# Inverse row products and transforms in pairs, with two banks more for the transforms

## The chip, the cores and the metric

The kernel runs on one Trainium2 chip, on all 8 of its cores. Each core works through six images, one after the other, with no exchange between cores. The time is that of one execution on the device in microseconds, taken on the slowest core; 808.47 us is the median of three runs (807.98 to 809.03).

The engines are named as in the profile: PE (TensorE, the matrix products; PEld is its load of weights), DVE (VectorE), ACT (ScalarE), POOL (GpSimd), and SP (SyncE), which issues the DMAs.

## The reference

Two blocks follow each other, both with a residual. The first one is a spectral mixer on 16 images of 32 x 32 pixels and 384 channels:

```python
h = jnp.einsum('bhwc,cm->bhwm', gn(x), w_pw1)            # first product, 384 -> 768 channels
h = star_scale * jnp.maximum(h, 0.0) ** 2 + star_bias
f = jnp.fft.rfft2(h, axes=(1, 2), norm='ortho')          # transform, 32 x 17 frequencies
o1 = relu(complex product of f with w1, in 8 blocks of 96 channels)
o2 = softshrink(complex product of o1 with w2)
y = jnp.fft.irfft2(o2, s=(H, W), axes=(1, 2), norm='ortho') + h
x = x + jnp.einsum('bhwm,mc->bhwc', y, w_pw2)            # last product, 768 -> 384, and the residual
```

The second block is a small mixture of convolutions on the normalised result; four of a core's six images serve only its gate. The change touches only the first block.

## The kernel before

**An image on PE.** The first product is cut into 16 tiles of 128 pixels by 384 channels: tiles 0 to 7 make the lower half of the hidden channels, tiles 8 to 15 the upper half (`pw1`, L583 to L602; two banks, 0 and 1, in turn). Each tile is nine matmuls in split precision. ACT takes a tile out of its bank with a relu (L981), squares the odd ones itself (L984), and POOL squares the even ones (L1600). When two tiles are squared, DVE makes their sum and difference in place, the row sums (`fold_rows`, L1143 and L1145).

The transform of the hidden channels goes in six channel tiles (numbered 0 to 5) with two parities each. One transform (`transform`, L622 to L631) is four matmuls of the hidden values against a table into two banks (`col_bank`, banks 4 and 5). ACT copies one bank (`fold_copy`, L1001), DVE adds and subtracts it with the other (`fold`, L1153 and L1155), and the finish puts the parts into the spectrum: DVE does it for the even parity (`fold_even`, by L481 to L485 and L1166), POOL for the odd one (`fold_odd`, the same L481 to L485). A transform waits until the fold before has emptied its banks. Tiles 0 to 2 need the row sums of the lower half, tiles 3 to 5 those of the upper half, the last of them included.

The spectrum then goes through the two layers of the mixer in eight units (`layer1_x`, L648; `layer1_y`, L658; `layer2_x`, L678 and after). The transforms of tiles 3 to 5 stand between the first units: that of tile 3 with even parity comes after unit 0 of the first layer and before unit 1. Then comes the last product (L711 to L713).

**The tail of the image before.** The end of an image is done beside the start of the next one. Its columns come back from memory by DMA, and six inverse row products (`inverse_rows`, L794 to L806, four matmuls into one bank each) turn them into pixels, to which DVE adds the input (`residual`, L1215). The banks of these products come from `tail_bank`, four banks (2, 3, 6, 7) in turn, so a product waits for the residual four places before it. The statistics of the result (`bn_x1`, L1220) follow on DVE.

**The order.** Each engine runs a program written out by hand, in order; semaphores hold an engine until what it needs is there. In the upper half of the first product of images 1 to 5 (tiles 8 to 13) a tile of PE is followed by one inverse row product of the image before and one transform:

```python
for n in range(NT, 2 * NT):
    pw1(b, n)
    if tail and n - NT < 2 * KC:
        inverse_rows(b - 1, n - NT)
    for group in groups_beside(b, n):
        transform(b, *group)
```

DVE follows the same loop: fold, finish of an even parity, residual, and after every second tile the row sums. In image 0 there is no image before; the transforms start two tiles later, beside tiles 10 to 15.

## Time and profile before

| | |
|---|---|
| median of three runs | 808.47 us |
| profiled execution, its own time | 805.82 us |
| its span on the slowest core | 803.7 us (the cores: 801.9 to 803.9) |
| PE busy | 761.9 us, 95% |
| PEld busy | 651.4 us, 81% |
| DVE busy | 579.5 us, 72% |
| POOL busy | 347.6 us, 43% |
| ACT busy | 332.8 us, 41% |
| mean granted clock of PE, by core | 0.990 to 0.996 |

A busy time counts the instructions that run, not those that wait. Matmuls overlap their neighbours in the pipeline, so their times in a timeline are longer than the distance from start to start; the distance tells what one costs. In a timeline, "x8" joins eight entries of one line; the four float32 matmuls of a transform or of a row product stand in it as eight. In brackets is how long the engine stood idle before, and for whom. The clock is the granted share of the full 2.4 GHz.

### The profile page before, as it was taken

Reading aid. Unit: us, or ns where it says so; the run is one execution under the profiler, and the core shown is the slowest. Engines: PE = TensorE matmul, PEld = TensorE weight load, DVE = VectorE, ACT = ScalarE, POOL = GpSimd, SP = SyncE. Lnnn points to the kernel's source line nnn. Section 1 sums busy time; section 2 is a strip of 40 time slices with the busy share of each in tenths; the row PEclk is TensorE's granted clock in tenths of the full one; section 3 lists DMA queues with packets and bytes.
Section 4 is the critical chain, followed back from the end, with each engine's and each line's share of the span. In section 5 each row is a group of like instructions: output and inputs, shape, how many; then the busy total and the mean of one; then the engine's idle time right before and its main releaser. Section 6 shows DMA issues by size and latency. Waiting matters only on the chain.

```text
span 803.7 us, 13379 instructions; the slowest of 8 cores (801.9 to 803.9 us)
## 1 busy us (share of the span) xinstructions
PE 761.9 (95%) x4846; PEld 651.4 (81%) x4846; DVE 579.5 (72%) x1419; ACT 332.8 (41%) x677; POOL 347.6 (43%) x504
## 2 busy tenths in 40 slices
PE   1989999999999999999999999999999999999986
PEld 0977679898779898779898779898779898778953
DVE  5678777468988468978468978468987578974455
ACT  2455442434452434452434452434452434453212
POOL 1238645036555036555036555037555036555000
PEclk9999999999999999999999999999999999999988
DMA  8431100520300430300520300520300420120004
GB/s 236 62 113 44 36 1 22 170 73 15 104 19 22 158 85 15 102 20 23 173 70 15 103 20 22 169 74 15 104 18 22 166 77 15 25 97 22 8 0 157
DMA packets 31668, 54.16 MB, mean 67 GB/s; under 512 B 9812, under 2 KB 21268, under 8 KB 31476
## 3 DMA queue, kind: packets, MB, share of 16 engines
q1 hardware_dynamic: 31604, 53.31, 22.5%
q8 instruction: 40, 0.66, 0.3%
q14 instruction: 24, 0.20, 0.1%
HBM read 32.25 MB, written 11.01 MB: 54 GB/s over the span
## 4 chain that ended last, share of the span: by engine, by line
PE 72%; DVE 14%; issue 6%; DMA 3%; ACT 2%; SPq 1%; POOL 1%; DVEq 0%; POOLq 0%; ACTq 0%
PE bank L648 8%; PE bank L628 7%; PE bank L711 5%; PE bank L713 5%; PE bank L712 5%; PE bank L691 5%; PE bank L658 4%; PE bank L599 4%; PE bank L601 4%; PE bank L600 4%; PE bank L804 3%; PE bank L764 3%; PE bank L678 3%; DVE mix_soft L1182 2%; PE bank L680 2%
## 5 line engine op out<-in xcount | busy, mean ns | idle before, releaser
L1615 POOL TENSOR_TENSOR mid_lo<-mid,mid_hi 128x288 fp32r<-128x288 f32 (+1 forms) x144 | 111.7, 779 | 116.5 <-ACT mid_hi L1016 113.3
L1600 POOL TENSOR_TENSOR hid<-hid 128x384 f32<-128x384 f32 x48 | 43.9, 915 | 228.8 <-ACT hid L981 228.8
L1622 POOL TENSOR_TENSOR mix_lo<-mix_soft,mix_hi 128x512 fp32r<-128x512 f32 x72 | 91.9, 1307 | 27.7 <-ACT mix_hi L1027 27.7
L711 PE MATMUL bank<-w_pw_hi,mix_hi 128*128 128x384 f32 x288 | 99.2, 344 | 0.0
L648 PE MATMUL bank<-spec,w 96*128 96x288 f32 (+1 forms) x384 | 98.4, 399 | 0.0
L713 PE MATMUL bank<-w_pw_hi,mix_lo 128*128 128x384 f32 x288 | 96.8, 336 | 0.0
L712 PE MATMUL bank<-w_pw_lo,mix_hi 128*128 128x384 f32 x288 | 96.7, 336 | 0.0
L599 PE MATMUL bank<-w_pw_hi,xn_hi 128*128 128x384 f32 x264 | 93.2, 353 | 0.0
L601 PE MATMUL bank<-w_pw_hi,xn_lo 128*128 128x384 f32 x264 | 88.7, 336 | 0.0
L600 PE MATMUL bank<-w_pw_lo,xn_hi 128*128 128x384 f32 x264 | 88.6, 336 | 0.0
L628 PE MATMUL bank<-tab,hid 128*128 128x136 f32 x576 | 82.0, 285 | 5.1 <-DVE mix L1155 5.1
L628 PEld LDWEIGHTS bank<-tab,hid 128*128 128x128 f32 x576 | 72.2, 190 | 15.3 <-issue 10.3
L981 ACT ACTIVATE hid<-bank 128x384 f32<-128x384 f32 x96 | 46.8, 490 | 88.3 <-PE bank L601 82.1
L648 PEld LDWEIGHTS bank<-spec,w 96*128 96x128 f32 x384 | 69.3, 189 | 15.7 <-issue 4.4
L1014 ACT ACTIVATE mid<-bank,bias1x 128x288 f32<-128x288 f32 (+1 forms) x96 | 46.8, 488 | 82.2 <-PE bank L648 82.2
L1182 DVE SCALAR_TENSOR_TENSOR mix_soft<-bank,below_at,mix_soft 96x288 f32<-96x288 f32 (+1 forms) x144 | 71.6, 497 | 5.1
L1143 DVE TENSOR_TENSOR hid<-hid 128x384 f32<-128x384 f32 x48 | 27.6, 575 | 63.2 <-ACT hid L984 63.1
L1178 DVE SCALAR_TENSOR_TENSOR mix_soft<-bank,bias,spec 96x288 f32<-96x288 f32 (+1 forms) x144 | 70.1, 487 | 2.0 <-PE bank L691 2.0
L678 PE MATMUL bank<-mid_hi,w2x_hi 128*96 128x288 f32 (+1 forms) x192 | 59.5, 310 | 5.0 <-DVE mix_soft L1182 2.7
L1016 ACT ACTIVATE mid_hi<-mid 128x288 fp32r<-128x288 f32 (+1 forms) x144 | 62.0, 431 | 4.6
L1001 ACT ACTIVATE mix<-bank 128x272 f32<-128x272 f32 x72 | 28.7, 398 | 76.5 <-PE bank L628 76.4
L1027 ACT ACTIVATE mix_hi<-mix_soft 128x512 fp32r<-128x512 f32 x72 | 40.0, 618 | 47.0 <-DVE mix_soft L1196 45.0
(182 smaller groups left out, 1661.8 us busy)
## 6 DMA issues: line engine op xcount, KB each, us to landing
xin<-in_x SPq DMA_DIRECT2D x33, 512.0 KB, 6.3
by_row<-mix SPq DMA_DIRECT2D x40, 192.0 KB, 5.0
spec<-by_row SPq DMA_DIRECT2D x40, 192.0 KB, 3.9
spec<-spec SPq DMA_DIRECT2D x36, 136.0 KB, 2.3
mix_soft<-spec SPq DMA_DIRECT2D x36, 72.0 KB, 2.0
mix_soft<-spec SPq DMA_DIRECT2D x36, 64.0 KB, 2.0
x_last<-in_x SPq DMA_DIRECT2D x3, 512.0 KB, 6.6
out<-xin SPq DMA_DIRECT2D x6, 256.0 KB, 2.5
```

Source lines behind the costliest of these rows:

```text
L599: mm(o, hi, w_pw1_hi[:, k, cols], start=(k == 0), stop=False)
L600: mm(o, hi, w_pw1_lo[:, k, cols], start=False, stop=False)
L601: i = mm(o, xn_lo[:, k, t], w_pw1_hi[:, k, cols], start=False, stop=(k == KC - 1))
L628: i = mm(col_bank[t // 2][:, t % 2 * 2 * NFOLD:(t % 2 + 1) * 2 * NFOLD], hid_m[m][:, 2 * t + 1 - parity, j * P:(j + 1) * P], fold_table_sb ...
L648: t = mm(o, w1_of[r][:, kb, 0:P], spec[:, slot(kb), r, lo:hi], start=(r == 0), stop=(r == 1))
L678: mm(o, w2x_hi[:, kb, cols], upper, start=True, stop=False)
L711: mm(o, hi, w_pw2_hi[:, k, :], start=(k == 0), stop=False)
L712: mm(o, hi, w_pw2_lo[:, k, :], start=False, stop=False)
L713: t = mm(o, lo, w_pw2_hi[:, k, :], start=False, stop=(k == 2 * HT - 1))
L1182: v.scalar_tensor_tensor(into, z, below_at[:, kb, part:part + 1], into, ALU.min, ALU.add).then_inc(soft_sb, 1)
L1615: g.tensor_tensor(mid_lo[at_], mid[at_], mid_hi[u // 4][at_], ALU.subtract).then_inc(mid_lo_sb, 1)
L1622: g.tensor_tensor(kept_of(mix_lo[tile], half), kept_of(mix_soft[tile], half), kept_of(mix_hi[:, tile], half), ALU.subtract).then_inc(mix_s ...
```

## The change

In the upper half, the row products and transforms no longer follow every tile. They come in pairs behind every second tile (9, 11 and 13 in images 1 to 5; 11, 13 and 15 in image 0): two inverse row products, then the two parities of one channel tile. For tiles 0 to 2 the odd parity has two banks of its own, banks 6 and 7 (`columns_bank`), so a transform waits for the fold two places before it instead of the one before. Banks 6 and 7 belonged to the row products, which in images 1 to 5 now have banks 2 and 3 alone (`pixel_bank`) and wait for the residual two places before. The last image's own tail, after all else, keeps its four banks. Layer 1, which uses banks 6 and 7 next, waits for all six folds where it had waited for all residuals. ACT and DVE follow the new order; POOL's order comes out as it was.

```diff
-        front_bank, l2_bank, col_bank, l1_bank, small_bank = bank[0:2], bank[0:4] + bank[5:6], bank[4:6], bank[6:8], bank[4]
+        front_bank, l2_bank, l1_bank, small_bank = bank[0:2], bank[0:4] + bank[5:6], bank[6:8], bank[4]
...
-        def groups_beside(b, n):
-
-            g = n - NT - (0 if b else 2)
-            return [divmod(g, 2)] if 0 <= g < 2 * HT else []
+        def pair_beside(b, n):
+
+            i = (n - NT) // 2 - (b == 0)
+            return [i] if n % 2 and 0 <= i < HT else []
+
+        def columns_bank(tile, parity):
+
+            return bank[6:8] if tile < HT and parity else bank[4:6]
+
+        def pixel_bank(b, n):
+            return bank[2 + n % 2] if b < NI - 1 else tail_of("pixels", n)
...
-                ge(pe, fold_sb, 4 * HT * b + 2 * tile + parity)
+                ge(pe, fold_sb, 4 * HT * b + 2 * tile + parity - (tile < HT))
+                if (b, tile, parity) == (0, 0, 1):
+                    pe.wait_ge(stencil_step, E)
...
-                elif b > 0:
-                    pe.wait_ge(x1_ready, 2 * KC * b)
+                else:
+                    pe.wait_ge(fold_sb, 4 * HT * b + 2 * HT)
...
-                if n >= 4:
-                    pe.wait_ge(x1_ready, 2 * KC * b + n - 3)
+                banks = 2 if b < NI - 1 else 4
+                if n >= banks:
+                    pe.wait_ge(x1_ready, 2 * KC * b + n + 1 - banks)
...
-                    if tail and n - NT < 2 * KC:
-                        inverse_rows(b - 1, n - NT)
-                    for group in groups_beside(b, n):
-                        transform(b, *group)
+                    for i in pair_beside(b, n):
+                        for half in range(2) if tail else ():
+                            inverse_rows(b - 1, 2 * i + half)
+                        for parity in range(2):
+                            transform(b, i, parity)
...
-                    for tile, parity in groups_beside(b, n):
-                        fold(b, tile, parity)
-                        if parity == 0:
-                            fold_even(b, tile)
-                    if tail and n - NT < 2 * KC:
-                        residual(b - 1, n - NT)
+                    for i in pair_beside(b, n):
+                        for parity in range(2):
+                            fold(b, i, parity)
+                        fold_even(b, i)
+                        for half in range(2) if tail else ():
+                            residual(b - 1, 2 * i + half)
```

On PE, before, this stands behind tiles 10 and 11 of image 1 (L599 to L601 are the first product, L804 the row products, L628 the transforms):

```order
L804 MATMUL bank2<-tab,spec 128x128 x4
L628 MATMUL bank4<-tab,hid0 128x136 [waits fold_sb,hid_ready]
L628 MATMUL bank4<-tab,hid0 128x136
L628 MATMUL bank5<-tab,hid0 128x136 x2
L599 MATMUL bank1<-w_pw1_hi,xn_hi 128x384 [waits relu_sb]
...
L804 MATMUL bank3<-tab,spec 128x128 x4
L628 MATMUL bank4<-tab,hid0 128x136 [waits fold_sb,hid_ready]
```

A tile of the first product separates the two row products, and neither of them waits for a residual. In the changed kernel this stands on PE behind tile 11 of image 1 (L814 are the row products, L637 the transforms, L606 the first product):

```order
L814 MATMUL bank2<-tab,spec 128x128 [waits x1_ready]
L814 MATMUL bank2<-tab,spec 128x128 x3
L814 MATMUL bank3<-tab,spec 128x128 [waits x1_ready]
L814 MATMUL bank3<-tab,spec 128x128 x3
L637 MATMUL bank4<-tab,hid0 128x136 [waits fold_sb,hid_ready]
L637 MATMUL bank4<-tab,hid0 128x136
L637 MATMUL bank5<-tab,hid0 128x136 x2
L637 MATMUL bank6<-tab,hid0 128x136 [waits fold_sb,hid_ready]
L637 MATMUL bank6<-tab,hid0 128x136
L637 MATMUL bank7<-tab,hid0 128x136 x2
L606 MATMUL bank0<-w_pw1_hi,xn_hi 128x384 [waits relu_sb]
```

Both row products now stand together and each waits for a residual (`x1_ready`), and the second transform has moved up behind the first, into other banks.

On DVE, before, the work of the same two rounds of image 1 is this (L1153 and L1155 are a fold, L481 to L1166 the even finish, L1215 a residual, L1143 and L1145 row sums):

```order
L1153 TENSOR_TENSOR mix<-bank4,mix 128x272 [waits copy_sb]
L1155 TENSOR_TENSOR mix<-bank4,mix 128x272 [waits fold_step]
L481 TENSOR_TENSOR spec<-mix 128x34x4 [waits fold_sb]
...
L1166 TENSOR_SCALAR spec<-spec,small 128x1 [waits dc_step]
L1215 TENSOR_TENSOR xin<-bank2,xin 128x512 [waits pix_ps]
L1153 TENSOR_TENSOR mix<-bank4,mix 128x272 [waits copy_sb]
L1155 TENSOR_TENSOR mix<-bank4,mix 128x272 [waits fold_step]
L1215 TENSOR_TENSOR xin<-bank3,xin 128x512 [waits pix_ps]
L1143 TENSOR_TENSOR hid1<-hid1 128x384 [waits square_act_sb,square_sb]
L1145 SCALAR_TENSOR_TENSOR hid1<-hid1 128x384 [waits sum_sb]
```

The first residual follows the first fold and the finish. In the changed kernel DVE has this behind tile 11 of image 1 (L1165 and L1167 the folds, L488 to L1178 the finish, L1227 the residuals, L1155 and L1157 the row sums):

```order
L1165 TENSOR_TENSOR mix<-bank4,mix 128x272 [waits copy_sb]
L1167 TENSOR_TENSOR mix<-bank4,mix 128x272 [waits fold_step]
L1165 TENSOR_TENSOR mix<-bank6,mix 128x272 [waits copy_sb]
L1167 TENSOR_TENSOR mix<-bank6,mix 128x272 [waits fold_step]
L488 TENSOR_TENSOR spec<-mix 128x34x4 [waits fold_sb]
...
L1178 TENSOR_SCALAR spec<-spec,small 128x1 [waits dc_step]
L1227 TENSOR_TENSOR xin<-bank2,xin 128x512 [waits pix_ps]
L1227 TENSOR_TENSOR xin<-bank3,xin 128x512 [waits pix_ps]
L1155 TENSOR_TENSOR hid1<-hid1 128x384 [waits square_act_sb,square_sb]
L1157 SCALAR_TENSOR_TENSOR hid1<-hid1 128x384 [waits sum_sb]
```

Both folds and the finish now come ahead of both residuals, and the row sums still follow the second residual.

## Rows read from the trace of the kernel before

**Rows 1.** The page, part 1: busy time, share of the span, instructions.

```profile
PE 761.9 (95%) x4846; PEld 651.4 (81%) x4846; DVE 579.5 (72%) x1419; ACT 332.8 (41%) x677; POOL 347.6 (43%) x504
```

**Rows 2.** Windows: stretch, length, busy time (instructions) by engine, clock, DMA.

```profile
165.94:286.20 120.26, 119.12 (x777) 104.08 (x777) 89.37 (x223) 51.98 (x107) 56.35 (x82) 1.00 0.22 67
173.00:187.00 14.00, 14.00 (x105) 14.00 (x104) 12.57 (x32) 4.98 (x11) 7.06 (x14) 1.00 0.10 22
...
53.00:57.00 4.00, 1.67 (x11) 1.38 (x9) 1.30 (x4) 3.50 (x6) 1.62 (x3) 1.00 0.37 83
```

**Rows 3.** Timeline of PE, image 1: start, length, engine, line, operation, count.

```profile
165.94 1.05 PE L804 MATMUL bank<-tab,spec 128*128 128x128 f32 x8
...
169.53 1.05 PE L804 MATMUL bank<-tab,spec 128*128 128x128 f32 x8
170.42 1.09 PE L628 MATMUL bank<-tab,hid 128*128 128x136 f32 x8
171.26 0.42 PE L599 MATMUL bank<-w_pw_hi,xn_hi 128*128 128x384 f32 x1
...
172.91 1.05 PE L804 MATMUL bank<-tab,spec 128*128 128x128 f32 x8
```

**Rows 4.** Timeline of PE, image 1, last tile and start of the layers.

```profile
186.78 0.34 PE L601 MATMUL bank<-w_pw_hi,xn_lo 128*128 128x384 f32 x1
...
187.82 0.34 PE L601 MATMUL bank<-w_pw_hi,xn_lo 128*128 128x384 f32 x1
187.99 2.10 PE L648 MATMUL bank<-spec,w 96*128 96x288 f32 x8
...
191.14 1.19 PE L628 MATMUL bank<-tab,hid 128*128 128x136 f32 x8
```

**Rows 5.** Timeline of DVE, image 1, two rounds of the upper half.

```profile
169.61 0.51 DVE L481 TENSOR_TENSOR spec<-mix 128x136 f32<-128x136 f32 x2
...
170.84 0.68 DVE L1215 TENSOR_TENSOR xin<-bank,xin 128x512 f32<-128x512 f32 x1
172.04 0.44 DVE L1153 TENSOR_TENSOR mix<-bank,mix 128x272 f32<-128x272 f32 x1 [0.51 <-ACT mix L1001]
172.51 0.44 DVE L1155 TENSOR_TENSOR mix<-bank,mix 128x272 f32<-128x272 f32 x1
172.87 0.68 DVE L1215 TENSOR_TENSOR xin<-bank,xin 128x512 f32<-128x512 f32 x1
173.47 0.55 DVE L1143 TENSOR_TENSOR hid<-hid 128x384 f32<-128x384 f32 x1
174.05 1.06 DVE L1145 SCALAR_TENSOR_TENSOR hid<-hid 128x384 f32<-128x384 f32 x1
```

**Rows 6.** Timeline of ACT, the same rounds: a copy and a relu.

```profile
171.61 0.40 ACT L1001 ACTIVATE mix<-bank 128x272 f32<-128x272 f32 x1 [0.83 <-PE bank L628]
173.11 0.49 ACT L981 ACTIVATE hid<-bank 128x384 f32<-128x384 f32 x1 [1.10 <-PE bank L601]
```

**Rows 7.** Timeline of PE, image 0: the transforms that waited.

```profile
43.55 1.17 PE L628 MATMUL bank<-tab,hid 128*128 128x136 f32 x8 [1.08 <-DVE mix L1155]
...
56.69 1.17 PE L628 MATMUL bank<-tab,hid 128*128 128x136 f32 x8 [2.33 <-DVE mix L1155]
```

**Rows 8.** Timeline of DVE, image 0: the fold that released the second.

```profile
56.10 0.44 DVE L1155 TENSOR_TENSOR mix<-bank,mix 128x272 f32<-128x272 f32 x1
```

**Rows 9.** Timeline of POOL, image 1: two squares.

```profile
166.77 0.83 POOL L1600 TENSOR_TENSOR hid<-hid 128x384 f32<-128x384 f32 x1 [2.32 <-ACT hid L981]
173.68 1.03 POOL L1600 TENSOR_TENSOR hid<-hid 128x384 f32<-128x384 f32 x1 [6.08 <-ACT hid L981]
```

**Rows 10.** Timeline of DVE, last residual and last row sums, images 1 and 5.

```profile
186.39 0.68 DVE L1215 TENSOR_TENSOR xin<-bank,xin 128x512 f32<-128x512 f32 x1
...
190.43 0.57 DVE L1145 SCALAR_TENSOR_TENSOR hid<-hid 128x384 f32<-128x384 f32 x1
...
672.69 0.57 DVE L1145 SCALAR_TENSOR_TENSOR hid<-hid 128x384 f32<-128x384 f32 x1
```

More of the change, by code:

```diff
@@ L625, in transform @@
                 pe.wait_ge(hid_ready, NT * b + RT * (m + 1))
-                ge(pe, fold_sb, 4 * HT * b + 2 * tile + parity)
+                ge(pe, fold_sb, 4 * HT * b + 2 * tile + parity - (tile < HT))
+                if (b, tile, parity) == (0, 0, 1):
+                    pe.wait_ge(stencil_step, E)
                 for t in range(RT):
-                    i = mm(col_bank[t // 2][:, t % 2 * 2 * NFOLD:(t % 2 + 1) * 2 * NFOLD],
+                    i = mm(columns_bank(tile, parity)[t // 2][:, t % 2 * 2 * NFOLD:(t % 2 + 1) * 2 * NFOLD],
                            hid_m[m][:, 2 * t + 1 - parity, j * P:(j + 1) * P],
@@ L800, in inverse_rows @@
                     pe.wait_ge(back_sb[1], NT // 2)
-                if n >= 4:
-                    pe.wait_ge(x1_ready, 2 * KC * b + n - 3)
+                banks = 2 if b < NI - 1 else 4
+                if n >= banks:
+                    pe.wait_ge(x1_ready, 2 * KC * b + n + 1 - banks)
                 for j in range(4):
-                    i = mm(tail_of("pixels", n)[:, j * P:(j + 1) * P], regrouped[4 * half + j][:, k * P:(k + 1) * P],
+                    i = mm(pixel_bank(b, n)[:, j * P:(j + 1) * P], regrouped[4 * half + j][:, k * P:(k + 1) * P],
                            table("row_inv"), start=True, stop=True)
@@ L1000, in fold_copy @@
                 act.wait_ge(spec_ps, 4 * HT * b + g + 1)
-                fn(folds[g % (2 * HT)][:, 2:4, :], col_bank[1][:, 0:2 * 2 * NFOLD].rearrange("p (a n) -> p a n", a=2),
+                fn(folds[g % (2 * HT)][:, 2:4, :], columns_bank(tile, parity)[1][:, 0:2 * 2 * NFOLD].rearrange("p (a n) -> p a n", a=2),
                    ACT.Copy).then_inc(copy_sb, 1)
@@ L1082, in iteration @@
                     relu(b, n)
-                    for group in groups_beside(b, n):
-                        fold_copy(b, *group)
+                    for i in pair_beside(b, n):
+                        for parity in range(2):
+                            fold_copy(b, i, parity)
                     if not tail and n == NT + 5:
@@ L1149, in fold @@
                 g = 2 * tile + parity
-                first = col_bank[0][:, 0:2 * 2 * NFOLD].rearrange("p (a n) -> p a n", a=2)
+                first = columns_bank(tile, parity)[0][:, 0:2 * 2 * NFOLD].rearrange("p (a n) -> p a n", a=2)
                 to, done = folds[g % (2 * HT)], 4 * HT * b + g + 1
@@ L1214, in residual @@
                 at_ = x_of(b)[:, k, by_half(half)]
-                v.tensor_tensor(at_, tail_of("pixels", n)[:, :], at_, ALU.add).then_inc(x1_ready, 1)
+                v.tensor_tensor(at_, pixel_bank(b, n)[:, :], at_, ALU.add).then_inc(x1_ready, 1)
             def bn(src, n, ready, count, done):
@@ L1439, in iteration @@
                         stencils_out()
-                    for tile, parity in groups_beside(b, n):
-                        fold(b, tile, parity)
-                        if parity == 0:
-                            fold_even(b, tile)
-                    if tail and n - NT < 2 * KC:
-                        residual(b - 1, n - NT)
+                    for i in pair_beside(b, n):
+                        for parity in range(2):
+                            fold(b, i, parity)
+                        fold_even(b, i)
+                        for half in range(2) if tail else ():
+                            residual(b - 1, 2 * i + half)
                     if n % 2 == 1 and n < 2 * NT - 1:
@@ L1637, in iteration @@
                 for n in range(NT, 2 * NT):
-                    for tile, parity in groups_beside(b, n - 2):
-                        if parity and tile < HT - 1:
-                            fold_odd(b, tile)
+                    for i in pair_beside(b, n - 2):
+                        if i < HT - 1:
+                            fold_odd(b, i)
                     square(b, n)
```

## The prediction

> **What bounds the kernel now.** I read the page first: PE is busy 95% of the span [rows 1], so what makes PE wait or issue more is paid in full, and what only moves work between the other engines costs nothing. The windows say how much slack PE has where the change acts: in one whole image (from its first inverse row product to that of the next, 120.26 us) PE is busy 119.12 us, and in 14 us of the upper half PE is busy all the time while DVE has 12.57 us of work [rows 2]. DVE is the second engine to watch: it is nearly full there, and PE and DVE pass work to and fro.
>
> Then the timeline of PE: one round of the upper half (one tile of the first product, four inverse row products, one transform) takes 3.38 us, from 169.53 to 172.91 [rows 3]. Nothing waits in it: the row products rotate through four banks, so a product waits for the residual of four rounds before, 13.5 us back.
>
> **What the merging itself is worth.** Two rounds become one double round with the same instructions: two tiles, eight row products, eight transforms. In a round the row products take 0.89 us (169.53 to 170.42), the transform 0.84 us up to the next start, and the tile the remaining 1.65 us [rows 3]. The tile's nine matmuls at 0.173 us (six of them from 186.78 to 187.82 [rows 4]) make 1.56 us. The 0.09 us over is no price for changing the kind of product, since the next start is shown that much early and the transform really takes 0.93 us; 0.89 + 0.93 + 1.56 is 3.38 us, with nothing left. So fewer changes of kind save nothing: a double round is 6.76 us of PE work, as before. One thing is saved: the first round of an image took 3.59 us (165.94 to 169.53), as its transform came up against the row sums of the lower half. The pair starts a tile later and does not: 0.21 us per image.
>
> **The first new wait: the pixel banks.** In images 1 to 5 the row products now have two banks, so the first of a pair waits for the residual of the pair before, and DVE does both folds, the even finish and only then that residual. From the start of one pair's row products, by rows: row products 2 x 0.89 = 1.79; from the first transform's start to ACT's copy 1.19 (170.42 to 171.61); to the fold 0.43 (171.61 to 172.04) [rows 3, 5, 6]; the second fold starts one transform later, 0.93; its second half 0.47 on and the finish 0.36 after that (172.04, 172.51, 172.87); the even finish 1.23 (169.61 to 170.84); the residual 0.68 [rows 5]; and 0.15 until PE goes on (in image 0 DVE ended at 56.10 + 0.44 and PE went on at 56.69 [rows 7, 8]). That is 7.23 us against 6.76 us of PE work: PE stands 0.47 us in front of the second and of the third pair. The transforms and the next product are queued behind the waiting row product, so nothing fills the hole, and the loop does not catch up, since the next pair starts from the late one.
>
> There is a second part. POOL squares a tile 0.57 us after ACT's relu starts (173.11 to 173.68) [rows 6, 9]. Counted from the first copy, that relu comes 1.50 + 0.93 us later and the square at 3.00 us, while the even finish runs from 2.19 to 3.42 us. Where DVE's combining of two SBUF tiles met such a square it took 1.06 us [rows 5], alone 0.57 us at 190.43 [rows 10], and the square itself 1.03 instead of 0.83 us [rows 9]. So the finish may lose 0.49 us. The Trainium skill, "SBUF — State Buffer", section "SBUF: two separate sides", says that VectorE and GpSimd share one pair of ports under an exclusive lock, and that an operation of VectorE with two SBUF inputs is blocked until the other's whole instruction is done; the 1.06 us agrees, and by the rule the loss would come near a whole square each time, the upper end of the sum below. Bounds from rows: nothing (the last adds slip in ahead of the square) to 0.83 us (a whole square). I take 0.49 us, the collision that the trace prices. A pair's wait is 0.47 + 0.49 = 0.96 us, twice per image 1.92 us; bounds 0.94 and 2.60.
>
> The Trainium skill, "Perfetto Trace Analysis", section "Matmuls" under "Optimizing Tensor Performance", advises that independent groups of matmuls rotate through different banks, so that the evacuation of one overlaps the next group. It speaks against this part: the transforms go from one pair of banks to two, where PE had no wait to lose in images 1 to 5, and the row products from four banks to two.
>
> **The second new wait: the row sums before the fourth transform.** The transform of tile 3 needs the last row sums of the image. Before, DVE's chain from its last residual to them took 4.61 us (186.39 to 190.43 + 0.57): residual, sums of the tile before, two statistics, last sums [rows 10]. PE wanted them at 191.14, 3.15 us after the first layer's start at 187.99 [rows 4], and they were there at 191.00. Now the last two residuals stand at the end of the third pair. Counted from that pair's row products: the next to last ends at 7.23 - 0.15 = 7.08, so the last starts at 7.08 - 0.68 + 0.60 (172.87 to 173.47 [rows 5]) = 7.00, and the row sums end at 11.61. PE needs them after 1.79 + 1.85 (two transforms) + 3.12 (two tiles) + 3.15 = 9.91. With the hand-over PE waits 1.85 us. A late finish of the third pair can add up to 0.83 us, but the square that delays it then no longer delays the sums: I take 1.95 us, bounds 1.85 and 2.68. Queued behind this transform on PE are the second unit of the first layer and all that follows.
>
> **What costs nothing, or gives a little.** The first layer's wait for the residuals goes, and its new one for the third tile's folds is met: they end 5.25 us after the pair's row products, the layer starts at 6.76. POOL's order does not change. ACT copies twice in a row, which ends before the next relu is due (4.3 against 5.4 us). SP's queue is not touched; its loads follow DVE's statistics, late by as much as everything else. In image 0 there are no row products; PE's waits of 1.08 and 2.33 us before two transforms [rows 7] go, but the first layer now waits for the third tile's last fold behind the same work of ACT, which lies at most 1.08 us earlier, by the first of the two. Between nothing and 1.08 us gained; I take 0.5.
>
> **Sum.** Images 1 to 5 are alike in the trace (in image 5 the last sums take the same 0.57 us, at 672.69 [rows 10]). Per image 1.92 + 1.95 - 0.21 = 3.66 us, five times 18.3, less 0.5: **17.8 us slower**. On the profiled execution's own 805.82 us that gives 823.6; its time lies 2.65 us under the median of the runs, so against the median of 808.47 us I say **826.3 us**. Ends: 5 x (0.94 + 1.85 - 0.21) - 1.08 = 11.8 us, 820.3; and 5 x (2.60 + 2.68 - 0.21) = 25.4 us, 833.8.
>
> **Rivals.**
> *Only one of the two waits.* If DVE's steps follow each other a little faster than in the gaps of today, the loop of 7.23 closes within 6.76 us and only the late row sums are left: 5 x (1.95 - 0.21) - 0.5 = 8.2 us, 816.7. For it: the margin is 0.47 us in a chain of nine steps. Against it: each step is a row, and the sum is one of latencies that DVE's load does not change.
> *Faster.* The holes come early in each image, and PE may win them back if the unit stage behind them has waits of its own in which the other engines get ahead. Then only the gains stay: 5 x 0.21 + 0.5 = 1.55 us, 806.9. It decides where PE's own idle time in an image exceeds the 3.87 us of new waits; the window says 120.26 - 119.12 = 1.14 us [rows 2], so little speaks for it.
> *The clock falls in the holes.* If the granted clock went to the lower of its two levels (1.2 of 2.4 GHz) after the longer wait, 3 us of matmuls per image at half speed would add 15 us: 841. Against it: in the window from 53 to 57 us, with PE busy 1.67 of 4 us, the granted clock stayed at 1.00 [rows 2].
>
> **How the numbers follow.** My forecast has 0.78, one wait alone 0.09, faster or level 0.08, the clock 0.05. A measurement of this kernel can tell about 0.2% (1.6 us) from no change. Faster by more than that has 0.05, within it 0.03, slower 0.92. The likeliest case alone runs from 820.3 to 833.8; to leave no more than 2 in 10 outside I reach down to the single wait and stop just under the upper end: 816 to 833.5.
>
> **What would show it.** In the changed trace PE should stand idle before the row products of the second and third pair of images 1 to 5, released by DVE's residual (ten waits of about 1 us, about 0.5 if the square misses the finish), and before the transform of tile 3, released by the row sums (five of about 1.9 us). No wait should stand before the first pair. DVE's finish should be longer where a square overlaps it. PE's busy time should hardly change. Wrong would be: PE without idle time in front of the row products, the last row sums ready before the fourth transform, or a unit stage that gives back what the holes cost.

## The result and the profile after

The changed kernel takes **825.73 us** (median of four runs, 825.28 to 827.51). The kernel before took 808.32 us beside it (807.98 to 809.03). The ratio is 1.021, with a 95% interval from 1.0186 to 1.0237: 17.4 us slower. The profiled execution took 825.74 us; its span on the slowest core is 823.8 us, and the cores lie further apart than before: 815.0 us (core 0) to 823.8 us (core 6), with mean granted clocks of 0.989 and 0.981. Before, all eight lay between 801.9 and 803.9 us. Some executions of these kernels take longer, with the cores of one die at a lower granted clock (905.97 us and 0.81 in one of the kernel before), and the medians below leave them out. The four forms to look at are the page, the waits, the timelines and the windows. In the changed kernel the first product is L606 to L608, the transform L637, the first layer L657 and L667, the row products L814, the folds L1165 and L1167, the finish L488 to L492 and L1178, the residuals L1227, the row sums L1155 and L1157, the statistics L1232; POOL squares at L1612.

The page after, part 1, to be held against [rows 1]: busy time, share of the span, instructions.

```profile
PE 772.1 (94%) x4846; PEld 658.6 (80%) x4846; DVE 570.5 (69%) x1419; ACT 332.6 (40%) x677; POOL 348.9 (42%) x504
```

PE runs the same 4846 instructions, yet is busy 10.2 us longer. That is already a sign: waiting does not add busy time, so something made PE's own work slower on this core. The waits of PE on core 6 (line waited for, releaser: total, times, longest):

```profile
PE bank L637 <- DVE hid L1157: 9.3, 5, 1.9
...
PE bank L657 <- DVE mix L1167: 3.4, 1, 3.4
...
PE bank L814 <- DVE xin L1227: 2.0, 10, 0.2
```

These are the two new waits and the one of image 0: five before tile 3's transform, for the row sums; ten before a pair of row products, for a residual (the 0.2 us shown is only what is left after the pipelined end of the tile; the distances below give the real loss); one before the first layer of image 0. Now the timeline of PE on core 0, image 1 and the start of the next pair series (start, length, line; in brackets the idle time and its releaser), beside [rows 3, 4]:

```profile
166.60 1.95 PE L814 MATMUL bank<-tab,spec 128*128 128x128 f32 x16
...
173.72 2.05 PE L814 MATMUL bank<-tab,spec 128*128 128x128 f32 x16 [0.20 <-DVE xin L1227]
...
180.95 2.05 PE L814 MATMUL bank<-tab,spec 128*128 128x128 f32 x16 [0.20 <-DVE xin L1227]
...
187.82 2.10 PE L657 MATMUL bank<-spec,w 96*128 96x288 f32 x8
189.85 1.19 PE L667 MATMUL bank<-spec,w 96*64 96x288 f32 x8
192.90 1.19 PE L637 MATMUL bank<-tab,hid 128*128 128x136 f32 x8 [1.86 <-DVE hid L1157]
193.93 1.89 PE L657 MATMUL bank<-spec,w 96*128 96x256 f32 x8
...
289.52 1.95 PE L814 MATMUL bank<-tab,spec 128*128 128x128 f32 x16
```

From the first pair to the second is 7.12 us and from the second to the third 7.23 us, where PE has 6.76 us of work; row products that start behind a wait take 1.89 us to the next start, where the first pair's take 1.78. From the first pair to the first layer it is 187.82 - 166.60 = 21.22 us for 3 x 6.76 = 20.28 us of work: 0.94 us lost, twice 0.47. Tile 3's transform starts at 192.90; the layer's step before it is worth 1.12 us from 189.85, so it is 1.93 us late. The whole image takes 289.52 - 166.60 = 122.92 us against 120.26 us [rows 2]: 2.66 us, which is 0.94 + 1.93 - 0.21. Nothing behind the holes gives any of it back.

Five times 2.66 is 13.3 us. Core 0's own span grew by 11.1 us (803.9 to 815.0), so nothing more is needed there; the slower cores grew by more. Here are the windows behind the hole on core 0, then on core 6 (stretch, length, busy time and instructions of PE, PEld, DVE, ACT, POOL, then the granted clock, DMA share, GB/s):

```profile
194.00:198.00 4.00, 4.00 (x26) 2.94 (x26) 2.67 (x6) 2.61 (x7) 1.46 (x2) 1.00 0.03 6
```

```profile
194.00:198.00 4.00, 3.08 (x11) 2.90 (x12) 1.84 (x3) 0.49 (x2) 1.53 (x2) 0.61 0.10 21
198.00:202.00 4.00, 4.00 (x27) 3.12 (x27) 2.73 (x8) 2.61 (x7) 1.45 (x2) 0.96 0.02 6
```

On core 6 the granted clock goes from 1.00 to the lower level (1.2 of 2.4 GHz) right behind the hole: 0.61 over the first 4 us and 0.96 over the next are 3.1 and 0.3 us at half speed. PE then issues 11 instructions where core 0 issues 26, though 0.93 us of that window are still the hole. Its timeline there, and the first row products of images 1 and 2:

```profile
168.62 1.95 PE L814 MATMUL bank<-tab,spec 128*128 128x128 f32 x16
...
194.93 2.18 PE L637 MATMUL bank<-tab,hid 128*128 128x136 f32 x8 [1.86 <-DVE hid L1157]
196.90 2.59 PE L657 MATMUL bank<-spec,w 96*128 96x256 f32 x8
...
293.07 1.95 PE L814 MATMUL bank<-tab,spec 128*128 128x128 f32 x16
```

The hole is the same 1.86 us, but the transform behind it takes 1.97 us from start to start instead of 1.03, and the image takes 124.45 us instead of 122.92: one such fall costs about 1.55 us (1.53 to 1.60 in the four of this core). Core 0 has none in images 1 to 5, core 6 four (images 1, 3, 4 and 5), all eight cores together 15 in 40 images. Before, there was none in any of the 40. In its whole span core 6 was at the lower level for 20.5 us more than the core of [rows 1]: 6.8 us in image 0 and four times 3.4 us. Half of that is the 10.2 us by which PE is busier.

### The profile page after: what moved, and what is told of

The parts are those of the page before. It is cut to its first block, busy times and chain, and to the rows that moved or that the text cites. A ratio compares the mean times of both kernels' runs of the same rounds, so it can differ in the third digit from the quotient of the medians.

```text
span 823.8 us, 13379 instructions; the slowest of 8 cores (815.0 to 823.8 us)
## 1 busy us (share of the span) xinstructions
PE 772.1 (94%) x4846; PEld 658.6 (80%) x4846; DVE 570.5 (69%) x1419; ACT 332.6 (40%) x677; POOL 348.9 (42%) x504
## 4 chain that ended last, share of the span: by engine, by line
PE 68%; DVE 20%; issue 6%; ACT 2%; DMA 1%; POOL 1%; SPq 0%; DVEq 0%; POOLq 0%; ACTq 0%
PE bank L657 8%; PE bank L637 6%; PE bank L720 5%; PE bank L722 5%; PE bank L721 5%; PE bank L700 5%; PE bank L667 4%; PE bank L606 4%; PE bank L814 4%; PE bank L608 4%; PE bank L607 4%; PE bank L773 3%; PE bank L687 3%; DVE mix L1165 2%; DVE mix_soft L1194 2%
## 5 line engine op out<-in xcount | busy, mean ns | idle before, releaser
L1627 POOL TENSOR_TENSOR mid_lo<-mid,mid_hi 128x288 fp32r<-128x288 f32 (+1 forms) x144 | 117.2, 817 | 135.5 <-ACT mid_hi L1027 132.5
L1612 POOL TENSOR_TENSOR hid<-hid 128x384 f32<-128x384 f32 x48 | 42.5, 886 | 228.2 <-ACT hid L992 228.2
L657 PE MATMUL bank<-spec,w 96*128 96x288 f32 (+1 forms) x384 | 104.0, 416 | 3.4 <-DVE mix L1167 3.4
L606 PE MATMUL bank<-w_pw_hi,xn_hi 128*128 128x384 f32 x264 | 91.7, 347 | 0.0
L637 PE MATMUL bank<-tab,hid 128*128 128x136 f32 x576 | 81.6, 291 | 9.5 <-DVE hid L1157 9.3
L657 PEld LDWEIGHTS bank<-spec,w 96*128 96x128 f32 x384 | 73.1, 200 | 20.5 <-issue 7.8
L637 PEld LDWEIGHTS bank<-tab,hid 128*128 128x128 f32 x576 | 74.8, 197 | 17.9 <-DVE hid L1157 11.8
L608 PE MATMUL bank<-w_pw_hi,xn_lo 128*128 128x384 f32 x264 | 88.7, 336 | 0.0
L1165 DVE TENSOR_TENSOR mix<-bank,mix 128x272 f32<-128x272 f32 x72 | 31.6, 439 | 64.3 <-ACT mix L1012 64.1
L1155 DVE TENSOR_TENSOR hid<-hid 128x384 f32<-128x384 f32 x48 | 29.7, 619 | 62.8 <-ACT hid L995 62.7
```

The lines of the kernel that those rows point to most:

```text
L606: mm(o, hi, w_pw1_hi[:, k, cols], start=(k == 0), stop=False)
L608: i = mm(o, xn_lo[:, k, t], w_pw1_hi[:, k, cols], start=False, stop=(k == KC - 1))
L637: i = mm(columns_bank(tile, parity)[t // 2][:, t % 2 * 2 * NFOLD:(t % 2 + 1) * 2 * NFOLD], hid_m[m][:, 2 * t + 1 - parity, j * P:(j + 1) * P],
L657: t = mm(o, w1_of[r][:, kb, 0:P], spec[:, slot(kb), r, lo:hi], start=(r == 0), stop=(r == 1))
L1627: g.tensor_tensor(mid_lo[at_], mid[at_], mid_hi[u // 4][at_], ALU.subtract).then_inc(mid_lo_sb, 1)
```

## The experiments

Three questions: are the two waits what the time goes into, and each worth what the sum said; is it the hole or the pairing that lowers the clock; and what does image 0 gain or lose. Each time stands against runs of the kernel before on the same chip (medians 807.8 to 808.1 us).

**Two banks for the row products, without pairs.** The kernel before, with only this part of the change:

```diff
+        def pixel_bank(b, n):
+            return bank[2 + n % 2] if b < NI - 1 else tail_of("pixels", n)
...
-                if n >= 4:
-                    pe.wait_ge(x1_ready, 2 * KC * b + n - 3)
+                banks = 2 if b < NI - 1 else 4
+                if n >= banks:
+                    pe.wait_ge(x1_ready, 2 * KC * b + n + 1 - banks)
```

> The kernel before (row products and transforms one by one) with its row products in two banks in place of four. Theory of the two holes: a residual ends about 2 us after its row product's successor has begun and the bank is wanted again two rounds (6.76 us) after the first, with the chain at 1.79 us less rows and one fold less, so nothing waits: 808.3 us, within 0.2%. Rival, the loss of two banks costs by itself whatever the order: 10 waits or more, 813 us or above.

Measured: 807.60 us, ratio 0.9999 (0.9986 to 1.0011). Two banks alone cost nothing: the residual two places back, some 6.8 us, is always done. The pairs are needed for the pair wait.

**Pairs, without the transforms' new banks.** The changed kernel with both parities in banks 4 and 5 and four banks for the row products, whose residuals the first layer then waits for again:

```diff
-            return bank[6:8] if tile < HT and parity else bank[4:6]
+            return bank[4:6]
...
-            return bank[2 + n % 2] if b < NI - 1 else tail_of("pixels", n)
+            return tail_of("pixels", n)
...
-                ge(pe, fold_sb, 4 * HT * b + 2 * tile + parity - (tile < HT))
+                ge(pe, fold_sb, 4 * HT * b + 2 * tile + parity)
```

> The changed order in pairs with the old banks: one pair of banks for both transforms, four for the row products. By the rows the second transform of a pair now waits for the first one's copy and fold, 1.19 + 0.43 + 0.47 + 0.44 + 0.15 - 0.93 = 1.75 us, 18 times: 31 us, less the ten pair waits of 0.47 us; the wait before tile 3's transform stays near 1.9 us: 845 to 855 us with the clock. Rival, that two transforms in a row do not need banks of their own: 820 to 826 us.

Measured: 848.99 us, ratio 1.0503 (1.0482 to 1.0523), in the range expected. The timeline of PE (core 0, image 1), two transforms of a pair:

```profile
175.57 1.09 PE L637 MATMUL bank<-tab,hid 128*128 128x136 f32 x8
178.25 1.16 PE L637 MATMUL bank<-tab,hid 128*128 128x136 f32 x8 [1.59 <-DVE mix L1168]
```

The second transform waits for the first one's fold, 2.68 us from start to start instead of 0.93. So the two banks more do remove a wait of 1.75 us, but one that only the pairs bring. With four banks no row product waits for a residual, so the pair wait needs the two banks as well as the pairs. The wait before tile 3, expected near 1.9 us, is 0.5 us here; 0.9 us more stand before the first layer, for the residuals. The clock fell in none of the 40 images (1 to 5 on eight cores), with three holes of 1.6 to 1.75 us in each.

**Residuals ahead of the finish on DVE.** If the pair wait is a chain through DVE, taking the 1.23 us of the finish out of it must remove it.

```diff
                             fold(b, i, parity)
-                        fold_even(b, i)
                         for half in range(2) if tail else ():
                             residual(b - 1, 2 * i + half)
+                        fold_even(b, i)
```

> The changed kernel with both residuals of a pair ahead of the even finish on DVE. Theory of the two holes: the loop from row products to residual loses the finish's 1.23 us, 7.23 - 1.23 = 6.0 us against 6.76 us of PE work, so the ten waits of 0.47 us before the second and third pair go (4.7 us); DVE's total up to the last row sums stays, so the five waits of about 1.9 us before tile 3's transform stay, and with them stretches of lower granted clock behind them on some cores. About 821 us. Rival, that standing in pairs costs PE by itself (banks, changes of kind): no change from 825.7 us.

Measured: 833.69 us, ratio 1.032 (1.029 to 1.0345): 8 us slower than the changed kernel where a gain was expected. The pair waits did go: on PE (core 3, image 1) the second pair comes 6.76 us behind the first, with no wait.

```profile
168.26 1.95 PE L814 MATMUL bank<-tab,spec 128*128 128x128 f32 x16
...
175.02 1.95 PE L814 MATMUL bank<-tab,spec 128*128 128x128 f32 x16
```

What came in their place, on DVE and on POOL of the same core:

```profile
173.42 1.28 DVE L1227 TENSOR_TENSOR xin<-bank,xin 128x512 f32<-128x512 f32 x2
174.62 1.08 DVE L488 TENSOR_TENSOR spec<-mix 128x136 f32<-128x136 f32 x2
175.62 0.50 DVE L489 TENSOR_TENSOR spec<-mix 128x68 f32<-128x68 f32 x1
...
177.15 0.55 DVE L1155 TENSOR_TENSOR hid<-hid 128x384 f32<-128x384 f32 x1
```

```profile
174.22 0.83 POOL L1612 TENSOR_TENSOR hid<-hid 128x384 f32<-128x384 f32 x1 [5.87 <-ACT hid L992]
175.01 1.02 POOL L488 TENSOR_TENSOR spec<-mix 128x136 f32<-128x136 f32 x2
```

The finish now begins 0.40 us behind POOL's square, and then runs beside POOL's own finish: its first two adds take 1.08 us instead of 0.50, the next one 0.50 instead of 0.23, the whole finish 2.53 us (174.62 to 177.15) instead of 1.23. The square is over at 175.05, so only the start of this loss stands beside the square; the larger part stands beside POOL's finish. The row sums queue behind it, and so PE's hole before tile 3's transform grows; the window behind it stands below.

```profile
194.75 1.92 PE L637 MATMUL bank<-tab,hid 128*128 128x136 f32 x8 [2.99 <-DVE hid L1157]
```

```profile
194.00:198.00 4.00, 3.25 (x12) 2.99 (x13) 2.03 (x5) 0.40 (x1) 0.00 (x0) 0.63 0.00 0
```

Behind holes of 3 us the clock fell in 38 of 40 images (the window row: 0.63), and in 18 of them it stayed low for 6.8 us, where a fall of the changed kernel lasted 3.4 us. The time taken out of the loop was paid in the second hole and at the lower clock.

In the changed kernel the finish began 0.80 us ahead of the square, was over before POOL's finish began, and lost nothing; here it met both, and lost 1.3 us. The Trainium skill, "SBUF — State Buffer", section "SBUF: two separate sides", says that of an operation of VectorE with two SBUF inputs and one of GpSimd, the one that starts first holds the shared port pair for its whole instruction. The square agrees with it: it kept its 0.83 us here, ahead of the finish, and took 0.94 us in the changed kernel, where adds of DVE were under way. One add does not fit a lock held for the whole instruction: in the changed kernel it began 0.03 us behind the square (172.59 against 172.56, rows in the next section) and kept its 0.23 us.

**Row sums ahead of the statistics.** The last row sums of an image no longer stand behind two statistics of 0.6 us.

```diff
-                    for i in range(2) if tail and n == 2 * NT - 2 else ():
-                        bn_x1(b - 1, i)
...
                             fold_rows(b, 2 * NT - 1)
-                            bn_x1(b - 1, 2)
+                            for i in range(3):
+                                bn_x1(b - 1, i)
```

> The changed kernel with the first two statistics of the image before moved from ahead of the last row sums to behind them. Theory of the two holes: the row sums come 1.2 us sooner, the five waits before tile 3's transform fall from 1.9 to about 0.7 us (6 us less), and as the hole is short the granted clock no longer falls behind it (the slowest core lost some 6 us by that): 813 to 816 us; the ten waits of 0.47 us before the pairs stay. If the clock's fall has nothing to do with that hole: 819 to 820 us. Rival, pairs cost by themselves: 825.7 us.

Measured: 812.03 us, ratio 1.0045 (1.0028 to 1.0062). PE's timeline at the same place (core 0):

```profile
191.56 1.19 PE L667 MATMUL bank<-spec,w 96*64 96x288 f32 x8
192.82 1.19 PE L637 MATMUL bank<-tab,hid 128*128 128x136 f32 x8
```

The distance is 1.26 us instead of 1.12, so 0.14 us is left of the hole of 1.93, and the clock stayed at 1.00 in all 40 images. The move takes 13.7 us off, of which the holes are 5 x 1.79 = 9.0 us; the other 4.7 us go with the falls of the clock, which are gone too. What remains over the kernel before is 3.9 us; the pair waits and the rest of the hole less the first round (0.94 + 0.14 - 0.21) make 0.87 us per image, 4.4 us in five, which the interval (2.3 to 5.0 us) holds.

**Both moves.** Residuals ahead of the finish, and row sums ahead of statistics and of the last finish; the statistics behind them move one unit later.

```diff
                         for half in range(2) if tail else ():
                             residual(b - 1, 2 * i + half)
+                        if not tail or i < HT - 1:
+                            fold_even(b, i)
...
                             fold_rows(b, 2 * NT - 1)
-                            bn_x1(b - 1, 2)
+                            fold_even(b, HT - 1)
+                            bn_x1(b - 1, 0)
```

> Pairs with DVE's order mended: residuals ahead of the finish, and the last row sums ahead of the third pair's finish and of all statistics. Theory of the two holes: no wait before the pairs, none or under 0.3 us before tile 3's transform, no lower clock in images 1 to 5; the 0.21 us per image of the first round stays gained, image 0 gains up to 1 us: 806 to 809 us, level with the kernel before or just under it. Rival, pairs cost by themselves: above 815 us.

Measured: 815.97 us, ratio 1.0093 (1.0066 to 1.0119): missed, and slower than the one move. The time alone is what the rival was given (pairs cost by themselves, above 815 us), but the trace shows a wait. Neither of the two old ones is left; this one is new (PE, core 4, image 1):

```profile
197.08 1.17 PE L637 MATMUL bank<-tab,hid 128*128 128x136 f32 x8 [1.52 <-DVE mix L1167]
```

Tile 3's odd transform waits for the even one's fold, which DVE reaches only after the postponed finish and a statistic. An image takes 121.82 us, 1.55 us more than before, 7.75 in five, against 7.9 us measured; the clock fell in one of the 40 images. What is pushed behind one deadline in DVE's queue arrives at the next one.

**Transforms ahead of the row products.** PE's order in a pair is turned round, and nothing else:

```diff
-                        for half in range(2) if tail else ():
-                            inverse_rows(b - 1, 2 * i + half)
                         for parity in range(2):
                             transform(b, i, parity)
+                        for half in range(2) if tail else ():
+                            inverse_rows(b - 1, 2 * i + half)
```

> The changed kernel with the two transforms of a pair ahead of its two row products on PE. Theory of the two holes: the chain from PE to DVE starts 1.79 us sooner in each pair, so the residuals end before the next row products are due (5.3 + 0.6 us against 6.76 plus) and the ten pair waits go; the last row sums end at 11.61 - 1.79 = 9.82 against 9.91, so the wait before tile 3's transform falls from 1.9 to about 0.1 us, and the granted clock no longer falls there: 807 to 809 us, what is left over the kernel before being image 0's. Rival, pairs cost by themselves: above 815 us. If POOL's square meets DVE's steps at the new times, 0.5 us per pair and row sum more: 810 to 813 us.

Measured: 807.24 us, ratio 0.9989 (0.9979 to 0.9998). The three pairs of image 1 on PE (core 0):

```profile
169.90 1.95 PE L814 MATMUL bank<-tab,spec 128*128 128x128 f32 x16
...
176.66 1.95 PE L814 MATMUL bank<-tab,spec 128*128 128x128 f32 x16
...
183.42 1.95 PE L814 MATMUL bank<-tab,spec 128*128 128x128 f32 x16
```

They are 6.76 us apart, PE's own work. DVE's chain starts with the transforms, so it starts 1.79 us earlier in the round, while the product that waits for it comes 1.85 us later. That closes both holes at once: no wait for a residual, none for row sums, and no lower clock in images 1 to 5. An image takes 120.07 us, 0.20 less than the 120.27 of before.

**The same with the row sums ahead as well**, measured twice:

> Transforms ahead of the row products, and the last row sums ahead of the statistics as in the second run. Theory of the two holes: no wait before pairs or before tile 3's transform in images 1 to 5, with 1.2 us to spare: 806 to 808.5 us, level with the kernel before or just under; the same as the run with the transforms first alone if that one has no wait left. Rival, pairs cost by themselves: above 815 us.

> The kernel with the transforms ahead of the row products and the row sums ahead of the statistics once more, as the neighbour of the next run: 806 to 808 us, 0.997 to 0.999 of the kernel before. The traces so far say that its images 1 to 5 have no new wait and that image 0 has one wait of 3.4 us and 6.8 us of lower clock behind it.

Measured: 806.56 us (ratio 0.9979, 0.9968 to 0.9990) and 807.09 us (0.999, 0.9981 to 0.9999). It keeps the 0.20 us per image, and the statistics' place no longer matters, as the hole is gone already.

**A hole without pairs.** The kernel before, with five statistics ahead of the last row sums instead of two:

```diff
-                    for i in range(2) if tail and n == 2 * NT - 2 else ():
+                    for i in range(5) if tail and n == 2 * NT - 2 else ():
                         bn_x1(b - 1, i)
```

> The kernel before, one by one, with three more statistics (five in all) ahead of the last row sums on DVE, which makes the row sums 1.8 us later and nothing else. Theory of the two holes: a wait of about 1.7 us before tile 3's transform in images 1 to 5 (8.5 us) and a granted clock that falls behind it in some of the images of some cores, as in the changed kernel (1.5 us each, 0 to 6 on the slowest core): 817 to 823 us, with no pairs at all. If the fall of the clock needs the pairs: 816 to 817 us and no stretch at the lower clock after image 0. Rival, that the hole is not what costs: 808 to 811 us.

Measured: 827.30 us, ratio 1.023 (1.0212 to 1.0255), more than expected. PE's timeline (core 1) and the window behind it:

```profile
189.56 1.19 PE L658 MATMUL bank<-spec,w 96*64 96x288 f32 x8
193.13 2.18 PE L628 MATMUL bank<-tab,hid 128*128 128x136 f32 x8 [2.38 <-DVE hid L1145]
```

```profile
193.00:197.00 4.00, 3.87 (x13) 3.51 (x14) 0.96 (x3) 0.40 (x1) 0.00 (x0) 0.50 0.00 0
```

The hole is 2.45 us (from 189.56 + 1.12 to 193.13), five times 12.3 us, and the clock fell in 25 of 40 images, in up to four on one core; at 1.55 us each, four are 6.2 us. Together that is 18.5 of the 19.5 us, in a kernel that has no pair, no second pair of banks and no wait for a residual. The falls come with the hole, and need no pairs.

**Half the hole.** The changed kernel with one of the two statistics moved behind the row sums:

```diff
-                    for i in range(2) if tail and n == 2 * NT - 2 else ():
+                    for i in range(1) if tail and n == 2 * NT - 2 else ():
                         bn_x1(b - 1, i)
```

> The changed kernel with one of the two statistics moved behind the last row sums, so that the row sums come some 0.6 us earlier and the hole before tile 3's transform should be about 1.3 us instead of 1.9. With both statistics moved the time was 812.0 us, with no hole and no lower clock behind it. Theory A (the fall of the clock belongs to the longer hole): few or no falls, 812.0 + 5 x 1.3 = 818.5 us, 817 to 820. Theory B (any hole at that place is enough): as many falls as in the changed kernel, up to four of 1.55 us on the slowest core: 822 to 825 us. Theory C (the time of the changed kernel is its waits alone and the clock adds nothing): 5 x 0.6 less than 825.7: 822.7 us, with no more and no fewer falls.

Measured: 817.37 us, ratio 1.012 (1.0106 to 1.0133): Theory A. The hole and the window behind it on core 0:

```profile
190.78 1.19 PE L667 MATMUL bank<-spec,w 96*64 96x288 f32 x8
193.08 1.19 PE L637 MATMUL bank<-tab,hid 128*128 128x136 f32 x8 [1.12 <-DVE hid L1157]
```

```profile
193.00:197.00 4.00, 3.92 (x26) 3.39 (x26) 3.30 (x7) 2.12 (x5) 2.17 (x3) 1.00 0.08 17
```

190.78 to 193.08 is 2.30 us instead of 1.12: a hole of 1.18 us, and no fall in any of the 40 images. Taking 0.75 us off each hole took 8.4 us off the time, of which the holes account for 5 x 0.75 = 3.8. The other 4.6 us go with the falls.

**Image 0 as before.** The transforms-first kernel with row sums ahead, but image 0 with single transforms and one pair of banks (the waits on the banks change with it):

```diff
+        def single_beside(b, n):
+            g = n - NT - 2
+            return [divmod(g, 2)] if b == 0 and 0 <= g < 2 * HT else []
...
-                    for i in pair_beside(b, n):
+                    for group in single_beside(b, n):
+                        transform(b, *group)
+                    for i in pair_beside(b, n) if tail else ():
```

> As the run beside it, but image 0 keeps the order and the banks of the kernel before: single transforms, two banks. Theory A (in image 0 the pairs lose, as one wait of 3.4 us brings a longer stretch at the lower clock than the waits of 1.08 and 2.33 us did): 0.5 to 1.5 us less than the run beside it, 805 to 806.5 us, and 0 to 3.4 us of lower clock in image 0 instead of 6.8. Theory B (the prediction's: image 0 gains 0.5 us by the pairs): 0.5 us more than the run beside it.

Measured: 805.76 us, ratio 0.9976 (0.9967 to 0.9986), 1.3 us under its neighbour: Theory A. The same stretch of image 0 on core 1, windows of the neighbour (pairs) and then of this kernel (singles):

```profile
57.00:61.00 4.00, 3.90 (x12) 2.35 (x14) 3.90 (x13) 1.66 (x4) 3.01 (x7) 0.65 0.67 215
61.00:65.00 4.00, 4.00 (x16) 2.88 (x13) 2.70 (x4) 1.57 (x4) 3.69 (x2) 0.50 0.00 0
```

```profile
57.00:61.00 4.00, 4.00 (x15) 2.93 (x13) 3.90 (x12) 1.34 (x3) 2.76 (x8) 0.57 0.90 325
61.00:65.00 4.00, 4.00 (x26) 2.85 (x24) 3.93 (x8) 2.76 (x6) 4.00 (x5) 1.00 0.16 30
```

With pairs the clock is low in both windows, with singles in the first alone. The low stretch is 3.4 to 10.2 us long by core with pairs, none to 3.4 us with singles. This kernel is the fastest of all that ran: 2.2 us under the one before, of which five times 0.20 is seen in the images; the rest I can't assign.

## Why the prediction was right, and where it was not

The time came out at 825.7 us against 826.3, but the sum of 17.8 us is right for partly wrong reasons: two errors took each other's place, and that they nearly cancel is luck.

- **The loop: right.** 7.23 us against 6.76 was worked out from rows, 0.47 us lost per wait. Measured were 7.12 us to the second pair and 7.23 us to the third, in each of the five images; with the 0.11 us of the slower start behind each wait, 0.47 us is lost ten times. That the hole is not filled and the loop does not catch up was right too, and with it the rivals "only one wait" and "faster" fell: ten waits for a residual, five for row sums, and the image longer by exactly their sum.
- **The collision of the even finish with POOL's square: mis-sized, 0.49 us taken, nothing found.** Ten times 0.49 is 4.9 us of the sum that is not there. The two did overlap, at the time worked out, but DVE was there first (core 0, DVE and then POOL):

```profile
171.76 0.50 DVE L488 TENSOR_TENSOR spec<-mix 128x136 f32<-128x136 f32 x2
...
172.59 0.23 DVE L492 TENSOR_TENSOR spec<-mix 128x68 f32<-128x68 f32 x1
172.86 0.21 DVE L1178 TENSOR_SCALAR spec<-spec,small 128x1 f32<-128x1 f32 x1
172.99 1.28 DVE L1227 TENSOR_TENSOR xin<-bank,xin 128x512 f32<-128x512 f32 x2
```

```profile
172.56 0.94 POOL L1612 TENSOR_TENSOR hid<-hid 128x384 f32<-128x384 f32 x1 [5.87 <-ACT hid L992]
```

  The finish takes its 1.23 us (171.76 to 172.99), and it is the square that takes 0.94 us instead of 0.83 [rows 9]. The price that I took, 1.06 us [rows 5], came from a place where POOL had begun 0.37 us earlier (173.68 against 174.05). That is a price of the other order, of one instruction. The pair's wait came out at its lower bound, 0.94 us per image, the case "the last adds slip in ahead of the square".
- **The wait before tile 3: right, 1.95 said, 1.93 found.** But its inner working was not quite this. The row sums met POOL (core 0, DVE, then POOL):

```profile
189.77 1.27 DVE L1232 BATCH_NORM_STATS2 stat<-xin 128x6 f32<-128x512 f32 x2
190.96 0.81 DVE L1155 TENSOR_TENSOR hid<-hid 128x384 f32<-128x384 f32 x1
191.81 1.03 DVE L1157 SCALAR_TENSOR_TENSOR hid<-hid 128x384 f32<-128x384 f32 x1
```

```profile
190.57 2.93 POOL L1627 TENSOR_TENSOR mid_lo<-mid,mid_hi 128x288 fp32r<-128x288 f32 x3
```

  The second half of the sums took 1.03 us where the sum had 0.57. They ended 11.89 us after the pair's row products, 0.28 us later than worked out; PE followed 0.06 us behind, not 0.15, and wanted them 0.11 us later. The 0.10 us that I added for a late finish was right in size only.
- **The first round: right.** The 0.21 us is seen bare in the transforms-first kernel: 120.07 against 120.27 us per image.
- **Two banks alone: right by the argument, and measured**: nothing.
- **The clock: wrong, and given 0.05 only.** I set it aside with one window of one core, 1.00 from 53 to 57 us [rows 2]. The same kernel's core 2, at the same place:

```profile
53.00:57.00 4.00, 1.67 (x12) 1.38 (x11) 1.70 (x5) 3.10 (x6) 2.01 (x4) 1.00 0.50 143
...
57.00:61.00 4.00, 4.00 (x12) 2.54 (x11) 3.90 (x12) 1.34 (x3) 2.76 (x8) 0.57 0.62 222
```

  The window held the hole, not what follows it. The fall comes behind the hole, and on this core and three others of the eight (0.57 to 0.71 in the same window), and on a fifth one in a later window, it was there to be read before the change. Core 0 happened to have none. On the slowest core of the changed kernel four falls of 1.55 us make 6.2 us, where the rival put 3 us into every image, 15 in all. The sign that hung on it failed as well: PE's busy time, which should hardly change, grew by 10.2 us.
- **Image 0: wrong sign.** Half a microsecond of gain was said. The first layer does start some 0.7 us earlier on the mean of the cores (56.65 us against 57.34; 57.21 on core 6 after, 57.69 on core 0 before), but one wait of 3.4 us in place of 1.08 and 2.33 us leaves PE at the lower clock for longer (6.8 us on most cores, where before it was 3.4 us or none). The run with image 0 as before is 1.3 us faster than its neighbour, so image 0 loses about 1 us net.

The account of the profiled executions, slowest core against slowest core: 13.3 us of holes, 6.2 us of falls, about 1 us of image 0, 20.5 in all; measured 19.9. By medians the difference is 17.4 us, since the profiled execution of before lay 2.5 us under its median (805.82 against 808.32). On the mean of the eight cores the span grew by 16.8 us (802.95 to 819.71): 13.3 of holes, 2.9 of falls (15 on eight cores), 0.7 ahead of image 1. The sum's errors were the collision, 4.9 us that are not there, and the clock with image 0, which it had too low by 7.7 us on the slowest core and by 4.1 us on the mean.

## What to carry to other kernels

When work is grouped on one engine, write down for each resource the longest chain from the grouped producer back to its reuse and compare it with the period: here 7.23 against 6.76 us, a loss of 0.47 us per wait that was readable before the change, and was cured by placing the producer of the chain first in the group. Price a hole by what follows it as well: look at the granted clock of the stretch behind existing holes, on every core, not at the hole itself and not on one core. Where two engines collide, ask which one starts first before taking a price from another collision.

## What the runs showed of the hardware

The share of images behind whose hole the clock fell grows with the hole at this place of the program: 1.18 us, 0 of 40; 1.93 us, 15 of 40; 2.45 us, 25 of 40; 3.05 us, 38 of 40. Cores with the same hole in the same image differ, and the cores' spans show it: 815.0 us with no fall, 818.1 with one, 818.7 to 821.2 with two, 823.8 with four. A hole of 1.5 us one transform later brought 1 in 40, and three holes of 1.6 to 1.75 us in each image, between the transforms of pairs, brought none. Whether the place counts beside the length was not tried.

Where DVE's finish and POOL's square met, the one that had begun first kept its time. Begun 0.80 us ahead, the finish took its 1.23 us and the square 0.94 instead of 0.83. Begun 0.40 us behind, the finish took 2.53 us, the larger part of it beside POOL's finish, and the square its 0.83.
